# Mixture of experts with the weights stationary: 352 token columns per chunk, and old output rows gathered, added and put back

### What does this kernel compute?

```python
flat = layernorm(x)                                  # x: [1250, 512], after the graph layer
logits = flat @ router_w.T                           # 8 experts
topk_vals, topk_idx = top_k(logits, 2)
topk_w = softmax(topk_vals)                          # dense_w[s, e]: weight of expert e, or 0
g = einsum('sd,edh->esh', flat, w_gate)
u = einsum('sd,edh->esh', flat, w_up)
y = einsum('esh,ehd->esd', silu(g) * u, w_down)
out = x + einsum('esd,se->sd', y, dense_w)
```

### What was edited?

Gate and up now have 128 x 128 weight blocks as the stationary side and 352 token columns as the moving side, so that their result is already turned for `down`. A chunk is 352 tokens of one expert, in sub-tiles of 128, 128 and 96 rows. `down` keeps its orientation: hidden values stationary, 512 output columns moving, once per sub-tile. Gate and up weights come in four pieces split by hidden columns (runs of 1 KB in memory) where they were split by rows (runs of 4 KB). The internal table is gone: `x` is stored to the output before the loop, the old rows of a chunk are gathered from it, VectorE adds them to the weighted result, and the sums are put back by a plain indirect DMA. `down` of a chunk now stands ahead of the gate and up products of the next. The counts of tiles become counts of chunks: `tiles` is the number of 352s in an expert's count, rounded up.

```diff
-    SLOTS = (2 * N + NX * P) // P
-    SURE = -(-2 * N // P)
+    CAP = 352
+    SUBS = [(0, P), (P, P), (2 * P, CAP - 2 * P)]
+    NSUB = len(SUBS)
+    LIMITS = [float(c * CAP) for c in range(1, -(-N // CAP))]
+    WIDE = NSUB * P
+    CHUNK = (2 * N + NX * CAP) // CAP
+    SLOTS = CHUNK * NSUB
+    SURE = NX
...
-    GUC, DC = KD, 2
+    GUC, DC = 4, 2
+    PARTW = GUC + DC
+    MPP = KH // GUC
...
 # SP
-            def load_gu(e, k):
+            def load_gu(e, q):
                 for half, w in enumerate((w_gate, w_up)):
-                    sp.dma_start(raw[:, k % SRING, half * H:(half + 1) * H], w[e, k * P:(k + 1) * P, :]
-                                 ).then_inc(s_raw[k % SRING], 16)
+                    sp.dma_start(raw[:, q % SRING, :].rearrange("p (k t c) -> p k t c", k=KD, t=2)[:, :, half, :],
+                                 w[e, :, q * MPP * P:(q + 1) * MPP * P].rearrange("(k p) c -> p k c", p=P)
+                                 ).then_inc(s_raw[q % SRING], 16)
...
-            sp.dma_start(xrows(sum_dram, 0, NT), x_sb[:, :, :]).then_inc(s_sum0, 16)
+            sp.dma_start(xrows(out, 0, NT - 1), x_sb[:, 0:NT - 1, :]).then_inc(s_sum0, 16)
+            sp.dma_start(out[(NT - 1) * P:N, :], x_sb[0:LASTN, NT - 1, :]).then_inc(s_sum0, 16)
...
             sp.wait_ge(s_all, 1)
-            most = N // 16 * 16
-            sp.dma_start(out[0:most, :].rearrange("(a r) d -> a (r d)", a=16),
-                         sum_dram[0:most, :].rearrange("(a r) d -> a (r d)", a=16)).then_inc(s_outd, 16)
-            sp.dma_start(out[most:N, :], sum_dram[most:N, :]).then_inc(s_outd, 16)
-            sp.wait_ge(s_outd, 32)
 # GpSimd
+            def old_rows(n):
+                if n:
+                    pool.wait_ge(s_added, 16 * NSUB * n)
+                for i, (_, w) in enumerate(SUBS):
+                    pool.indirect_dma_start(old[0:w, i, :], None, out[:, :], column(slot_i, n, i)
+                                            ).then_inc(s_old[i], 16)
+            def put_results(n):
+                for i in range(NSUB):
+                    pool.wait_ge(s_old[i], 16 * (n + 1))
+                for i, (_, w) in enumerate(SUBS):
+                    pool.wait_ge(s_ysb, 1 + NSUB * n + i + 1)
+                    pool.indirect_dma_start(out[:, :], column(target, n, i), y_sb[0:w, i, :], None,
+                                            bounds_check=N - 1, oob_is_err=False).then_inc(s_added, 16)
 # ScalarE
+            def silu(n, m):
+                act.wait_ge(s_gu, n * 2 * KH + (2 * m + 1))
+                act.wait_ge(s_hl, n * KH + (m + 1))
+                act.activation(act_m[:, m % 2, :], ps[:, m % 2, 0:CAP], ACT.Silu).then_inc(s_sig, 1)
+            def hidden_high(n, m):
+                act.wait_ge(s_hid, n * KH + (m + 3))
+                act.copy(hT2_h[:, m, :], act_m[:, m % 2, :]).then_inc(s_hh, 1)
 # VectorE
+            def hidden(n, m):
+                dve.wait_ge(s_sig, n * KH + (m + 3))
+                dve.wait_ge(s_gu, n * 2 * KH + (2 * m + 2))
+                dve.tensor_tensor(act_m[:, m % 2, :], act_m[:, m % 2, :], ps[:, 2 + m % 2, 0:CAP], ALU.mult
+                                  ).then_inc(s_hid, 1)
+                dve.wait_ge(s_hh, n * KH + (m + 1))
+                dve.tensor_tensor(hT2_l[:, m, :], act_m[:, m % 2, :], hT2_h[:, m, :].bitcast(F32), ALU.subtract
+                                  ).then_inc(s_hl, 1)
+            def result(n, i):
...
+                dve.scalar_tensor_tensor(out=y_sb[0:w, i, :], in0=ps[0:w, 6 + i % 2, :],
+                                         scalar=w_slot[0:w, bass.ds(slot, 1)], in1=old[0:w, i, :],
+                                         op0=ALU.mult, op1=ALU.add).then_inc(s_ysb, 1)
 # TensorE
+            def gate_up(n, e):
+                pe.wait_ge(s_rl, n * NSUB + NSUB)
+                for m in range(KH):
+                    q, c = m // MPP, m % MPP
+                    if c == 0:
+                        pe.wait_ge(s_wl, e * PARTW + (q + 1))
+                    for half, free in enumerate((s_sig, s_hid)):
+                        pe.wait_ge(free, n * KH + (m + 1))
+                        for k in range(KD):
+                            a = (k * 2 + half) * MPP * P + c * P
+                            last = three([ps[:, 2 * half + m % 2, 0:CAP]], (gu_h[q][:, a:a + P], gu_l[q][:, a:a + P]),
+                                         [(rT_h[:, k, :], rT_l[:, k, :])], k == 0, k == KD - 1)
+                        last.then_inc(s_gu, 1)
+            def down(n, i, e):
...
+                    last = three([ps[0:w, 6 + i % 2, :]], (hT2_h[:, k, a:a + w], hT2_l[:, k, a:a + w]),
+                                 [(dn_h[c][:, d], dn_l[c][:, d])], k == 0, k == KH - 1)
...
             with pe.Fori(0, last) as j:
-                n = row_tile(j)
-                turn_hidden(n)
-                gate_up(n + 1, expert_of(n + 1))
-                turn_rows(n + 2)
-                down(n, expert_of(n))
-            turn_hidden(last)
-            keep_warm(8, 0)
-            down(last, NX - 1)
+                n = within(j)
+                turn_rows(n + 1, 0)
+                turn_rows(n + 1, 1)
+                e = expert_of(pe, n)
+                down(n, 0, e)
+                turn_rows(n + 1, 2)
+                down(n, 1, e)
+                down(n, 2, e)
+                gate_up(n + 1, expert_of(pe, n + 1))
+            for i in range(NSUB):
+                down(last, i, NX - 1)
```

More of the change, by code:

```diff
@@ L91, in gnn_moe_program @@
         xn = at("xn", O_XN, [NT, D])
[L93 to L96, removed]
+        hT2_h = at("hT2_h", 0, [KH, CAP], F32R)
+        old = at("old", 11 * KB, [NSUB, D])
+        act_m = at("act_m", 17 * KB, [2, CAP])
+        rT_h = at("rT_h", O_XN, [KD, CAP], F32R)
+        rT_l = at("rT_l", O_XN + 5 * KB + KB // 2, [KD, CAP], F32R)
+        hT2_l = at("hT2_l", O_XN + 11 * KB, [KH, CAP], F32R)
+        rows = at("rows", O_AGG + 2 * KB, [NSUB, D])
         xnT = at("xnT", O_XN, [NT, KD, P])
@@ L226, in xrows, with chunk, expert_of, within @@
             return ap[a * P:b * P, :].rearrange("(c p) d -> p c d", p=P)
-        def row_tile(n):
-            return nc.s_assert_within(n, 0, SLOTS, skip_runtime_bounds_check_because="at most SLOTS tiles")
+        def chunk(n):
+            return bass.ds(n, 1) if not isinstance(n, int) else slice(n, n + 1)
         def flag(engine, row, n):
[L234 to L239, removed]
+            return engine.value_load(tile_v[0:1, row, chunk(n)], min_val=0, max_val=1)
+        def expert_of(engine, n):
+            return engine.value_load(tile_v[0:1, 0, chunk(n)], min_val=0, max_val=NX - 1)
+        def within(n):
+            return n if isinstance(n, int) else nc.s_assert_within(
+                n, 0, CHUNK, skip_runtime_bounds_check_because="at most CHUNK chunks")
         def normed(engine, g, b):
@@ L371, in _, with column @@
             pool.wait_ge(s_x2d, 32)
+            def column(table, n, i):
+                return bass.IndirectOffsetOnAxis(ap=table[0:SUBS[i][1], n * NSUB + i:n * NSUB + i + 1], axis=0)
             def rows_of(n):
[L373 to L388, removed]
@@ L389, in _ @@
-            pool.wait_ge(s_sum0, 16)
-            pool.wait_ge(s_target, 1)
[L391 to L400, removed]
@@ new lines, in _, with work @@
+            pool.wait_ge(s_target, 1)
+            pool.wait_ge(s_tab, 1)
+            def work(n):
+                if n + 1 < SURE:
+                    rows_of(n + 1)
+                elif n + 1 < CHUNK:
+                    with pool.If(flag(pool, 2, n + 1)):
+                        rows_of(n + 1)
+                old_rows(n)
+                put_results(n)
+                if SURE <= n + 1 < CHUNK:
+                    with pool.If(flag(pool, 2, n + 1)):
+                        work(n + 1)
@@ L405, in _ @@
+            for n in range(SURE):
+                work(n)
         @block.scalar
@@ L486, in _, with high @@
                     act.copy(uT_h[:, n % 2, m, 0:w], u32[:, i % 2, 0:w]).then_inc(s_uh, 1)
-            def part_gu(k, e):
-                act.wait_ge(s_raw[k % SRING], 32 * (e * 2 + (k // SRING + 1)))
-                act.copy(gu_h[k][:, :], raw[:, k % SRING, :]).then_inc(s_guh, 1)
+            def high(q, e):
+                act.wait_ge(s_raw[q % SRING], 32 * (e * 2 + (q // SRING + 1)))
+                act.copy((gu_h + dn_h)[q][:, :], raw[:, q % SRING, :]).then_inc(s_wh, 1)
             act.wait_ge(s_l1, NC * KD)
-            for k in range(SRING):
-                part_gu(k, 0)
+            for q in range(SRING):
+                high(q, 0)
             act.wait_ge(s_bvar, 1)
@@ L542, in rows_high @@
[L542 to L550, removed]
-            act.activation(warm[:, 1:2], warm[:, 0:1], ACT.Silu)
@@ L570, in _ @@
-            with act.Fori(0, last) as j:
-                n = row_tile(j)
[L572 to L580, removed]
-                with act.If(ends):
[L582 to L588, removed]
@@ L589, in _, with rows_high @@
```

(194 more changed lines are left out.)

183 lines of the change are left out of this document (62 added, 121 removed).

### What did one profiled run look like?

How to read it: one execution, slowest core, us unless ns; L and a number is a source line. 1 busy time by engine, 2 the same in 40 slices (tenths; PEclk the granted TensorE clock), 3 DMA queues, 4 the chain that set the end, 5 groups by cost and what they waited for, 6 DMA issues and landing times.

```text
span 818.2 us, 12129 instructions
## 1 busy us (share of the span) xinstructions
PE 730.1 (89%) x3145; PEld 535.2 (65%) x3146; DVE 472.0 (58%) x794; ACT 354.7 (43%) x375; POOL 240.1 (29%) x224
## 2 busy tenths in 40 slices
PE   0468797999998999958999999999999999999991
PEld 0334343444445887837878888888888888888881
DVE  7468685888885447678274534743456346453420
ACT  2467675878664514613233422533334324352210
POOL 1577777777700000003122112221121221211110
PEclk9889898999999999859999999999999999999996
DMA  8989999999960111535474443724635247343115
GB/s 300 355 287 395 400 404 403 392 404 402 406 222 1 52 59 45 206 115 194 167 231 120 135 155 128 231 57 127 226 128 177 79 142 242 95 134 104 13 18 147
DMA packets 48523, 161.59 MB, mean 197 GB/s; under 512 B 5934, under 2 KB 5950, under 8 KB 43464
## 3 DMA queue, kind: packets, MB, share of 16 engines
q1 hardware_dynamic: 27344, 101.14, 33.0%
q0 software_dynamic: 18288, 54.87, 21.5%
q10 hardware_dynamic: 2872, 5.37, 1.8%
HBM read 146.99 MB, written 16.92 MB: 200 GB/s over the span
## 4 chain that ended last, share of the span: by engine, by line
PE 59%; DMA 11%; issue 10%; POOL 10%; DVE 5%; DVEq 2%; ACT 1%; POOLq 0%; ACTq 0%
PE ps L1055 14%; PE ps L1059 14%; PE ps L1057 14%; POOL xg L355 9%; PE ps L1103 9%; DMA rows<-x_rows,slot_i 5%; PE ps L1049 4%; DMA xg<-xn_rows,srcT 3%; DMA sum_rows<-y_sb,target 2%; PE ps L1198 1%; DVE stats L621 1%; DVEq L708 1%; DMA x_sb<-in_x_dram 1%; DMA xn_rows<-xn 1%; DVE onehot L713 0%
## 5 line engine op out<-in xcount | busy, mean ns | idle before, releaser
L1103 PE MATMUL ps<-ea,onehot 128*128 128x512 f32 (+1 forms) x386 | 184.0, 625 | 33.4 <-DVE onehot L713 32.7
L355 POOL DMA_INDIRECT xg<-xn_rows,srcT x157 | 151.5, 965 | 68.9 <-issue 46.6
L1103 PEld LDWEIGHTS ps<-ea,onehot 128*128 128x128 f32 (+1 forms) x386 | 73.3, 198 | 113.8 <-issue 102.7
L383 POOL DMA_INDIRECT sum_rows<-y_sb,target x24 | 52.4, 2184 | 317.5 <-DVE y_sb L954 317.5
L1055 PE MATMUL ps<-gu_h,rT_h 128*128 128x512 f32 x384 | 105.1, 395 | 1.8 <-DVE rT_l L934 1.5
L689 DVE TENSOR_TENSOR ea<-ea,ps 128x1024 f32<-128x1024 f32 (+1 forms) x79 | 92.2, 1207 | 24.1 <-ACT ps L443 23.8
L443 ACT COPY ps<-xg 128x1024 f32<-128x1024 f32 (+1 forms) x79 | 77.6, 1006 | 60.9 <-DMA xg<-xn_rows,srcT 40.7
L1057 PE MATMUL ps<-gu_l,rT_h 128*128 128x512 f32 x384 | 102.8, 390 | 0.0
L1059 PE MATMUL ps<-gu_h,rT_l 128*128 128x512 f32 x384 | 102.7, 389 | 0.0
L941 DVE TENSOR_TENSOR hid<-hid,ps 128x512 f32<-128x512 f32 x48 | 30.8, 683 | 120.5 <-ACT hid L540 120.5
L540 ACT ACTIVATE hid<-ps 128x512 f32<-128x512 f32 x48 | 26.1, 596 | 167.3 <-PE ps L1059 167.3
(11 more groups left out here) (194 smaller groups left out, 853.5 us busy)
## 6 DMA issues: line engine op xcount, KB each, us to landing
ea<-in_edge_attr_dram SPq DMA_DIRECT2D x39, 1024.0 KB, 8.0
raw<-in_L_ffn_w_gate_dram SPq DMA_DIRECT2D x32, 512.0 KB, 4.0
raw<-in_L_ffn_w_up_dram SPq DMA_DIRECT2D x32, 512.0 KB, 5.0
raw<-in_L_ffn_w_down_dram SPq DMA_DIRECT2D x32, 512.0 KB, 4.8
sum_rows<-x_sb SPq DMA_DIRECT2D x1, 2560.0 KB, 15.2
xg<-xn_rows,srcT POOLq DMA_INDIRECT x157, 7.7
out_dram<-sum_rows SPq DMA_DIRECT2D x1, 2496.0 KB, 9.3
x_sb<-in_x_dram SPq DMA_DIRECT2D x3, 768.0 KB, 6.6
```

Source lines behind the costliest of these rows:

```text
L355: pool.indirect_dma_start(xg[0:parts, g % RING, j, :], None, xn_dram[:, :], bass.IndirectOffsetOnAxis(ap=srcT[0:parts, g, j:j + 1], axis=0 ...
L383: pool.indirect_dma_start(sum_dram[:, :], bass.IndirectOffsetOnAxis(ap=target[:, n:n + 1], axis=0), y_sb[:, :], None, compute_op=ALU.add). ...
L1103: pe.matmul(acc, onehot[0:parts, j, :], ea[0:parts, r, j, :], start=(j == 0), stop=(j == width - 1)).then_inc(s_seg, J // width)
```

### How fast was the old version?

| what | value |
|---|---|
| median of 3 runs | 818.15 us (816.97 to 823.37) |
| profiled execution, its own time | 819.94 us |
| its span | 818.2 us |
| TensorE products busy | 730.1 us (89%), 3145 instructions |
| TensorE weight loads busy | 535.2 us (65%) |
| VectorE busy | 472.0 us (58%) |
| ScalarE busy | 354.7 us (43%) |
| GpSimd busy | 240.1 us (29%) |
| mean granted TensorE clock | 0.954 |
| chain that ended last | PE 59%, DMA 11%, issue 10%, POOL 10%, DVE 5% |

### What did the forecast say?

The prediction took the kernel before as bound by TensorE at full clock in the MoE loop. It summed 371 + 4 (start) + 387 (eight chunks) + 4 (slot weights, last result) + 5 (put) = 771 us, range 758 to 800.

### Did it help?

Run time went down by 2.7%.

The changed kernel takes 797.28 us (median, 794.88 to 799.16) against 819.62 us (816.97 to 823.37): ratio 0.9725, 95% interval 0.9703 to 0.9748. It is 22.3 us faster, where 48 were forecast.

What follows compares the result with a forecast made beforehand.

Steps and rivals of the forecast that it cites:

- the step per chunk: MoE loop: time follows columns, 0.16 us per product of 352, so 48.4 us per chunk where three tiles took 53.2.
- slot weights and last result: Term of 4 us added to the eight chunks' 387 us.
- The number of chunks: MoE loop: eight chunks if every expert fits one; an expert over 352 tokens costs a further 48.4 us.
- The step that failed: MoE loop: splitting, 1.9 and 2.3 us per piece plus some 2.3 per hidden block, fits under TensorE's 7.7 us; almost no bubbles.
- the loads: Gate and up weights in the MoE loop: their runs of 1 KB have time enough.
- The tail's term: Kernel's end: the 10.3 us of copy to the output go, the 5 us of a put stay.
- The start: Ahead of the first products: three gathers and longer slot tables delay them from 371.1 us by about 4.

### Why was the prediction right in the loop and wrong in the first chunk?

**What the measured 22 us are.** The kernel is 22.3 us faster, 23.0 in the profiles from the first row gather of the MoE to the end (453.4 to 430.4). The main gain is the loop's: a group of up to 352 tokens goes through an expert in 48.64 us where three tiles of 128 took 53.16, 36.2 us over eight experts. The end gives 7.1 us. Against this stand 5.2 us more from the first gather to the first product (11.5 for 6.3), and the main loss, the reason why only 22 are left: the first chunk of 352 tokens, where TensorE loses 19.5 us. Of these 13.5 are idle time in which it waits for VectorE and ScalarE, 3.9 are products at half clock behind these waits, and some 2.1 are the very first products, at half clock too. (From the first product to the issue of the last write, the changed kernel takes 21.7 us more than eight regular chunks, the kernel before 6.5 more than its 24 tiles: 15.2 us of loss, net.) With the slot-weight table and one weight split moved ahead in VectorE's order and the next expert's three weight splits left out of the first chunk, the kernel took 781.3 us instead of 797.3.

**What the forecast missed.** It had 771 us; the profiled span is 793.5. The first chunk adds 19.5 us to the forecast, the end 3.2 (8.2 after the last write's issue, 5 forecast), the step per chunk 1.5 over all chunks; slot weights and last result took 2.8 where 4 were put, and the first product came 0.5 earlier. The device time is another 2.1 us longer than the span (1.7 in the kernel before); the forecast added up times of the span and put this at nothing.

**The step per chunk was right.** The forecast took the time of a product as set by its columns, 0.16 us for 352, and came to 48.4 us per chunk; measured were 0.16 and 48.64. (Its terms add up to 53.0 us for three tiles and 48.3 for a chunk, not 53.2 and 48.4; nothing hangs on it.) The Trainium skill, in "TensorE: Matmul & The Clock Gate", section "Back-to-back issue gap", gives N / 2.4 + 2.5 ns at full clock for a product by itself, and about 131 ns at 512 columns for a stream in which each product loads its weights. By the first 352 columns are an estimated 149 ns and 512 are 216. The trace, a stream with a weight load for each product, has 160 and 227: about 11 ns more than the first, and far from the second; the measurement decides.

**The number of chunks was right.** An expert with over 352 tokens was the risk named, since three tiles per expert only say 257 to 384. There are eight chunks.

**The step that failed: that the splitting on ScalarE and VectorE fits under the 7.7 us that TensorE needs for two hidden blocks, with almost no bubbles.** That holds in the loop, where TensorE is busy in every microsecond between 500 and 700. It was then used for all eight chunks. In the first one VectorE has to split four of the first expert's six pieces (the other two come earlier), the first three of the second expert, 2.3 us each, and build the slot table's factors (3.1 us) besides its eight hidden blocks, all in one order with waits on ScalarE inside. It is busy for 28.0 of the 50.1 us up to the first product of `down`, so the work would fit; its order did not. The traces show two waits: 4.55 us for a SiLU that stood behind a `down` piece asked for late, and 8.97 us for the table of slot weights, which stood behind the second expert's splits. In the kernel before, the same work was spread over three tiles: its trace has the table ready at 385.4 us, long before its first use at 408.6, and the second expert's first three pieces split only from 413.1 on.

```profile
385.24 0.18 DVE L1008 SCALAR_TENSOR_TENSOR w_slot<-w_sum,ps 128x27 f32<-128x27 f32 x1
...
413.14 6.70 DVE L843 TENSOR_TENSOR gu_l<-raw,gu_h 128x2048 fp32r<-128x2048 f32 x3 [2.15 <-issue]
```

**What the runs showed.** With the slot table alone moved ahead, the kernel took 790.6 us; with the split of the first expert's third piece alone moved ahead, 792.7; with both, 789.8, where the two idle stretches and the half clock behind them had promised 780 to 782. From the first gather to the end these are 7.1, 5.8 and 10.9 us less than the changed kernel (of the 10.9, some 1.3 came from fewer slow products at the very start, by luck). Behind each wait stood another one of the same cause: the next rows' splits, which waited for the second expert's third piece (3.62 us idle, then half clock again). Only with the second expert's three splits left out did TensorE run through, and 16.0 us came back by the medians, 18.0 from the first gather to the end; the waits and the slow clock behind them had been 17.4. That the work of VectorE and ScalarE in this chunk, in its order, is the cause is shown; that a better order alone would bring all of it back isn't. The Trainium skill says in "TensorE: Matmul & The Clock Gate", section "Architectural detail: the array is 16× 32×32, not 1× 128×128", that VectorE and ScalarE take their instructions strictly in order. The traces agree: a table step of 0.2 us waited behind splits that it had no need of.

**Not the loads.** The gate and up weights now come in runs of 1 KB. Loaded in runs of 4 KB the kernel took 798.3 us, the same, with both waits in place (4.60 and 9.05 us). The Trainium skill, "DMA: Bandwidth & Descriptors", section "Specifications", puts the shortest transfer at full rate at 512 bytes; by that too the shorter runs should cost nothing.

**The tail's term was mis-sized.** The forecast let 10.3 us go for the copy to the output and kept 5 for the last write. Measured, the 15.3 us from the last add's issue to the end became 8.2 from the last write's, a gain of 7.1. The copy left out of the kernel before, by itself, brought 4.6 us by the medians and 2.9 in the tail. The reason stands in the traces: GpSimd closes with a step of 7.1 to 7.3 us that begins when its program ends. In the kernel before that step ran beside the copy, so only some 3 us of the copy showed. The other 4.2 us came because GpSimd no longer waits for the last write itself (5.0 us for the last add to land in the kernel before); VectorE does, and GpSimd's closing step begins 0.8 us after the issue. The forecast had no such step: it ended the kernel with the put.

**The start was right in sum, in part by luck.** The first product came at 374.5 us of the span, where 375 was forecast and the kernel before had 371.1. But the part above the MoE, the same code, happened to end 1.8 us earlier in this execution (its end varies from 363 to 371 us); from the first gather the first product came 5.2 us later than before, and the first products, at full clock in the kernel before, were at half clock, which had no term in the forecast.

### What carries over to other kernels?

When a loop gets longer steps, price its first pass by itself: list what each in-order engine has to finish in it, prologue work and prefetch for the next step together, and ask which short step that others wait for stands behind a long one that nobody needs yet. A wait taken away there may only show the next: the two idle times that the trace named, with the half clock behind them, promised 16 to 17 us, and two reorderings gave 7.5 by the medians, 10.9 from the first gather to the end. Don't price a final copy from its issue to the end of the span: find what else closes beside it, and which engine waits for the last transfer.

### What did the hardware show that was not expected?

- After 8.9 us without a product TensorE's granted clock was 0.50 over the next 5.3 us (12 products at 0.43 us, 0.23 at full clock, its level of 2.4 GHz; 0.50 is 1.2 GHz), and after 4.6 us idle it was 0.64 over 4.3 us. A wait of 3.6 us also ended in a stretch at 0.51. The same length need not cost the same: after 4.4 us idle, with the slot table moved ahead, it was 0.50 over 5 us (18 products, where 2.9 us are usual). Each such wait cost some 1 to 2.7 us more than its length.
- The very first products came at half clock in all six changed kernels, 4 to 15 of them, though TensorE's instructions up to there are the same; in the kernel before they had the full clock (1.00 from 371 to 375).
- 72,592 DMA packets instead of 48,016, for the same bytes, made no difference to the time (430.4 and 430.5 us from the first row gather to the end); the up weights landed 5.6 and 5.3 us after their issue.
- GpSimd's queue closes with a DRAIN of 7.1 to 7.3 us in all eight traces (7.26 in the kernel before, 7.13 in the changed one), whether its last transfer adds or writes plainly; in the kernel before and the changed one VectorE's took 0.8 and 0.02 us. It begins when GpSimd's program ends, so a wait for the last transfer lengthens the kernel by less when another engine does it: 12.4 us from the last issue to the end with the wait on GpSimd and no copy, 8.2 with it on VectorE. The first of these transfers adds and takes 5.0 us to land, the second writes plainly and takes 2.8 (medians). That difference is not what shortened the tail: the last write was issued at 785.3, and even 5.0 us would have it landed at an estimated 790.3, ahead of the 793.2 at which GpSimd closes.
